# A two-attention transformer layer on eight cores: another order of chunks and another rule in the list schedule

### Which function is being tuned?

```python
x = x + latent_attention(layernorm(x))   # 8 heads of 128, 2 key groups, latent width 32, causal
x = x + ffn(layernorm(x))                # fp4_linear: gate, up (256 -> 704), down (704 -> 256)
x = x + rotary_attention(layernorm(x))   # 16 heads of 16, one key head, causal, biases
x = x + ffn(layernorm(x))                # the same weights again

def fp4_linear(x, w):                    # both operands rounded to FP4 in blocks of 16
    return einsum('bsk,nk->bsn', fp4_quant_dequant(x), fp4_quant_dequant(w))
def ffn(x):
    return fp4_linear(silu(fp4_linear(x, w_gate)) * fp4_linear(x, w_up), w_down)
```

### Which lines change?

The order of chunks is changed in both attentions, the weights of the feed-forward are loaded behind the second stack of queries instead of the third, and some estimated durations are a little longer. In the list schedule, each engine's next job was the one that could begin first, with the length of the path behind it only breaking ties; now it is the one with the longest path behind it among those that can begin within `patience` ns of the first (100 in the latent stage, 50 in the rotary stage). Among the engines, the job that begins first is placed first, as before.

```diff
-WEIGHTS_AFTER = 2
+WEIGHTS_AFTER = 1
...
-PLACES = (1, 3, 0, 2)
-LATENT_PLACES = (0, 1, 3, 2)
+PLACES = (2, 3, 1, 0)
+LATENT_PLACES = (0, 1, 2, 3)
...
-LATENT = Attention(..., T, 3, 4, 2, LATENT_PLACES)
-ROTARY = Attention(..., OWN, 4, 4, CHUNKS, PLACES)
+LATENT = Attention(..., T, 3, 4, 2, LATENT_PLACES, 100)
+ROTARY = Attention(..., OWN, 4, 4, CHUNKS, PLACES, 50)
...
-            best = {}
+            first, could = {}, {}
             for name, n in heads.items():
...
                 begins = max(at, free[engine])
                 rank = -tail[key]
-                found = (begins, rank, at, name, where)
-                if engine not in best or found < best[engine]:
-                    best[engine] = found
-            if not best:
+                could.setdefault(engine, []).append((rank, begins, at, name, where))
+                first[engine] = min(first.get(engine, begins), begins)
+            if not first:
...
-            begins, rank, at, name, where = min(best.values())
+            taken = [min(of for of in found if of[1] <= first[engine] + self.patience) for engine, found in could.items()]
+            begins, rank, at, name, where = min((begins, rank, at, name, where) for rank, begins, at, name, where in taken)
...
-            p.job("piece", "PE", piece, max(120, w * 0.44), ...)
+            p.job("piece", "PE", piece, max(120, w * 0.458), ...)
...
-        p.job("scores", "PE", ("scores", u, k, bank), max(120, fills * 0.45) + 50 * masked,
+        p.job("scores", "PE", ("scores", u, k, bank), max(120, fills * 0.46) + 85 * masked,
```

More of the change, by code:

```diff
@@ L61, with __init__ @@
 class Attention:
-    def __init__(self, name, heads, dim, dt, parts, pairs, kv_groups, value_cols, scale, queries, slots, probs_slots, buffers, places):
+    def __init__(self, name, heads, dim, dt, parts, pairs, kv_groups, value_cols, scale, queries, slots, probs_slots, buffers, places, patience):
         self.name, self.heads, self.dim, self.dt, self.parts, self.pairs = name, heads, dim, dt, parts, pairs
@@ L74, in __init__ @@
         self.slots, self.probs_slots, self.buffers = slots, probs_slots, buffers
-        self.chunk_order = list(places)
+        self.chunk_order, self.patience = list(places), patience
         self.sums_apart = value_cols == 32
@@ L116, in pieces @@
         return found
-PLACES = (1, 3, 0, 2)
-LATENT_PLACES = (0, 1, 3, 2)
-LATENT = Attention("latent", 8, 32, F32R, 2, [(0, 0), (1, 0), (0, 1)], 2, 32, 128 ** -0.5, T, 3, 4, 2, LATENT_PLACES)
-ROTARY = Attention("rotary", 16, 16, BF16, 3, [(0, 0), (0, 1), (0, 2), (1, 0), (1, 1), (2, 0)], 1, 16, 0.25, OWN, 4, 4, CHUNKS, PLACES)
+PLACES = (2, 3, 1, 0)
+LATENT_PLACES = (0, 1, 2, 3)
+LATENT = Attention("latent", 8, 32, F32R, 2, [(0, 0), (1, 0), (0, 1)], 2, 32, 128 ** -0.5, T, 3, 4, 2, LATENT_PLACES, 100)
+ROTARY = Attention("rotary", 16, 16, BF16, 3, [(0, 0), (0, 1), (0, 2), (1, 0), (1, 1), (2, 0)], 1, 16, 0.25, OWN, 4, 4, CHUNKS, PLACES, 50)
 class Plan:
@@ L133, with __init__ @@
            ("ACT", "ACT"): 110, ("PE", "PE"): 0}
-    def __init__(self, slots, spare):
-        self.slots, self.spare = slots, spare
+    def __init__(self, slots, spare, patience):
+        self.slots, self.spare, self.patience = slots, spare, patience
         self.early = set()
@@ L308, in plan_latent @@
 def plan_latent(att):
-    p = Plan(att.slots, SCORE_BANKS)
+    p = Plan(att.slots, SCORE_BANKS, att.patience)
     units, steps = att.units, att.steps
@@ L388, in plan_latent @@
             w, masked = piece[4], piece[5]
-            p.job("piece", "PE", piece, max(120, w * 0.44), [("stack", c), ("stack_half", 0)] + [("stack_keys", k) for k in range(c + 1)], holds=True)
+            p.job("piece", "PE", piece, max(120, w * 0.458), [("stack", c), ("stack_half", 0)] + [("stack_keys", k) for k in range(c + 1)], holds=True)
             p.job("read", "DVE", ("from", *piece), 90 + 1.25 * w if masked else 75 + 1.02 * w, [piece] + ([("masks",)] if masked else []), frees=piece)
```

### What does the profiler show before the change?

How to read it: one execution, slowest core, us unless ns; L and a number is a source line. 1 busy time by engine, 2 the same in 40 slices (tenths; PEclk the granted TensorE clock), 3 DMA queues, 4 the chain that set the end, 5 groups by cost and what they waited for, 6 DMA issues and landing times.

```text
span 743.7 us, 13368 instructions; the slowest of 8 cores (738.0 to 743.7 us)
## 1 busy us (share of the span) xinstructions
PE 710.0 (95%) x4182; PEld 403.4 (54%) x4182; DVE 555.0 (75%) x1356; ACT 372.9 (50%) x783; POOL 297.7 (40%) x347
## 2 busy tenths in 40 slices
PE   8899999999999999999899999999999999999997
PEld 4454555554445445453677887787553333354554
DVE  2366689999999998830389999997679999832543
ACT  3423434623555656687144446555265217697711
POOL 5221036714776876978433444544220000002120
PEclk9999999999999999999999999999999999999999
DMA  8551061030000000000130000000100000000000
GB/s 235 128 128 23 18 186 34 17 87 16 1 1 2 16 2 2 16 2 15 27 56 4 1 1 1 1 1 1 30 1 1 2 16 1 1 18 23 2 28 8
DMA packets 22302, 21.50 MB, mean 29 GB/s; under 512 B 8634, under 2 KB 16828, under 8 KB 22204
## 3 DMA queue, kind: packets, MB, share of 16 engines
q1 hardware_dynamic: 20988, 18.28, 9.9%
q0 software_dynamic: 768, 1.57, 0.9%
q10 hardware_dynamic: 480, 0.79, 0.5%
HBM read 11.29 MB, written 0.62 MB: 16 GB/s over the span
## 4 chain that ended last, share of the span: by engine, by line
PE 26%; DVE 12%; issue 7%; ACT 3%; POOL 2%; POOLq 0%; ACTq 0%; DVEq 0%
PE rotary_ps_out L1732 4%; PE rotary_ps_slot L1771 3%; PE rotary_ps_scores L1714 3%; PE rotary_ps_slot L1688 3%; PE rotary_ps_scores L1771 3%; PE rotary_ps_slot L1788 3%; DVE rotary_ps_slot L2067 2%; DVE rotary_piece_max L2065 2%; ACT rotary_probs L1822 2%; DVE rotary_h_work L2134 1%; PE rotary_ps_scores L1788 1%; PE rotary_ps_slot L1751 1%; DVE rotary_h_source L2153 1%; PE rotary_ps_slot L1780 1%; PE rotary_ps_slot L1747 1%
## 5 line engine op out<-in xcount | busy, mean ns | idle before, releaser
L1210 ACT ACTIVATE latent_probs<-latent_ps_scores 128x512 f32<-128x512 f32 (+1 forms) x320 | 148.6, 540 | 121.0 <-PE latent_ps_scores L1070 70.7
L1295 POOL TENSOR_TENSOR latent_both<-latent_probs 128x512 f32<-128x512 f32 (+2 forms) x144 | 157.9, 1117 | 65.4 <-ACT latent_probs L1210 64.6
L1355 DVE TENSOR_REDUCE latent_piece_max<-latent_ps_slot 128x1 f32<-128x512 f32 x192 | 119.5, 680 | 9.1 <-PE latent_ps_slot L1024 8.8
L1024 PE MATMUL latent_ps_slot<-latent_k_stack,latent_q_stack 96*128 96x512 f32 (+3 forms) x320 | 117.2, 414 | 2.6 <-issue 1.0
L1070 PE MATMUL latent_ps_scores<-latent_q_stack,latent_k_stack 98*128 98x512 f32 (+1 forms) x320 | 109.2, 397 | 1.1 <-ACT latent_probs L1210 0.8
L1822 ACT ACTIVATE rotary_probs<-rotary_ps_scores 128x512 f32<-128x512 f32 (+3 forms) x160 | 72.1, 550 | 51.2 <-PE rotary_ps_scores L1714 41.2
L1024 PEld LDWEIGHTS latent_ps_slot<-latent_k_stack,latent_q_stack 96*128 96x128 f32 x320 | 56.2, 189 | 49.3 <-DVE latent_piece_max L1355 20.5
L1070 PEld LDWEIGHTS latent_ps_scores<-latent_q_stack,latent_k_stack 98*128 98x128 f32 x320 | 59.6, 191 | 30.5 <-ACT latent_probs L1210 17.7
L1359 DVE CUSTOM_DVE_ANT_0 latent_ps_slot<-latent_ps_slot,future_q 128x128 f32<-128x128 f32 (+3 forms) x128 | 59.5, 514 | 18.7 <-PE latent_ps_slot L1024 18.6
L1094 PE MATMUL latent_ps_out<-latent_probs,latent_v_tiles 128*32 128x512 f32 (+3 forms) x640 | 66.7, 534 | 0.6 <-ACT latent_probs L1210 0.6
L2005 POOL TENSOR_TENSOR rotary_quantized<-rotary_h_work,rotary_h_scale 128x704 f32<-128x704 f32 x20 | 29.0, 1450 | 87.9 <-DVE rotary_h_work L2134 82.1
(11 more groups left out here) (254 smaller groups left out, 1206.7 us busy)
## 6 DMA issues: line engine op xcount, KB each, us to landing
latent_q_stack<-w_gate_up_T_high SPq DMA_DIRECT2D x28, 128.0 KB, 2.4
x_tok<-in_x SPq DMA_DIRECT2D x4, 512.0 KB, 10.5
latent_q_stack<-w_gate_up_T_low SPq DMA_DIRECT2D x14, 128.0 KB, 2.4
latent_inverse_all<-latent_inverse SPq DMA_DIRECT2D x28, 64.0 KB, 2.0
latent_k_stack<-latent_k_part POOLq DMA_DIRECT2D x24, 64.0 KB, 2.0
raw_gu<-in_w_gu SPq DMA_DIRECT2D x1, 1408.0 KB, 8.8
latent_probs<-in_wqT_a SPq DMA_DIRECT2D x1, 1024.0 KB, 9.9
latent_probs<-in_wo_a SPq DMA_DIRECT2D x1, 1024.0 KB, 10.5
```

The costliest lines, as they stand in the source:

```text
L1024: nc.tensor.matmul(out[:, 0:w], stacks.q[0:MROW, u % att.ring, row * P:(row + 1) * P], stacks.k[0:MROW, g % att.kv_groups, c * CH:c * CH + ...
L1210: nc.scalar.activation(probs[:, s % att.probs_slots, bank, off:], ps_s[number % SCORE_BANKS][:, off:], ACT.Exp, scale=att.scale).then_inc( ...
L1295: nc.gpsimd.tensor_tensor(both[:, a % SUM_BUFFERS, bank, off:], probs[:, 2 * pair % att.probs_slots, bank, off:], probs[:, (2 * pair + 1) ...
L1355: nc.vector.reduce_max(piece_max[:, u, row, c:c + 1], scored, AX_X).then_inc(slot_read, 1)
```

### How long did it take before?

| | |
|---|---|
| time, median of 3 runs | 744.56 us (744.38 to 761.76) |
| the profiled execution | 745.5 us, span of its slowest core 743.7 us |
| TensorE busy | 710.0 us, 95% |
| VectorE busy | 555.0 us, 75% |
| ScalarE busy | 372.9 us, 50% |
| GpSimd busy | 297.7 us, 40% |
| VectorE, busy tenths in 40 slices of 18.6 us | 2366689999999998830389999997679999832543 |

### Did it help?

The kernel now needs 1.5% less time.

| | |
|---|---|
| time, median of 4 runs | 735.31 us (733.04 to 751.59); the kernel before beside it 746.89 us |
| ratio to before | 0.9853, interval 0.9808 to 0.9899 |
| the profiled execution | 734.88 us, span of its slowest core 733.1 us; the eight cores 720.7 to 733.1 us, before 738.0 to 743.7 us |
| TensorE, VectorE, ScalarE, GpSimd busy | 695.8, 545.3, 373.2, 296.9 us |

The kernel is 1.5% faster, 9 to 11 us of the 27 forecast.

The account below looks back on a forecast made before the run. The prediction took the kernel to wait, where the change acts, on VectorE first and the drain behind it second. From 744.6 us, -12 (latent) and -14 (rotary) gave 718.6, say 718 us, range 698 to 738.

Parts of the forecast that it names:

- a gain of over 2%: Whole kernel: the outcome of being faster by over 2%, given a chance of 0.70.
- Looking ahead by rank gives nothing beyond this: Both attention stages: choosing jobs by longest path was to add no gain beyond the latent and rotary terms.
- The latent term of -12 us: Latent stage: 25 us of weight rounding leaves VectorE's saturated stretch, longer drain costs 10; net about -15, counted as -12.
- The rotary term of -14 us: Rotary drain: chunk 0 last leaves two pairs instead of six, four fewer, 28 us; half counted, -14.
- the forecast move of a feed-forward tile: Rotary stage: the feed-forward tile of chunk 1 moves into the tail; no size of its own.
- No net term: First rotary unit: twelve feed-forward tiles needed instead of eight, offset by a larger unit filling the bubble behind the sixteenth.
- The strongest way to the other side: First rotary unit's wait for four more tiles delays attention, longer latent drain is not repaid: 758 us; chance of slower 0.08.

### Why the prediction missed the size

The change gains 1.5% (ratio 0.9853, to 735.3 us), and most of that is the rotary stage, shorter by 9 us on the median core: the new order of chunks 2, 3, 1, 0 together with the rule by rank (take the job with the longest path behind it among those that can begin soon) cuts the drain between the last score piece and the last value product from 52.4 to 34.9 us. The latent stage could have given 10 us, as it did on the one core whose clock stayed up, and gave 4.5 on the median core, because the clock fell on seven of eight cores behind an idle time of TensorE of 1.86 us. With eight products without use in that gap the kernel took 728.9 us. On core 6, the slowest of both profiled executions, 4.5 us came from the latent stage and 6.1 us from the rotary stage.

Forecast was 718 us with a range of 698 to 738. The time lies in the range, but the gain is 9 to 11 us and not 27, and a gain of over 2%, held to be likely, did not come. That the time lies in the range is in part luck: the sum was made of the orders and the early load, with the rule at nothing, and a kernel of just these took 757.2 us.

- **"Looking ahead by rank gives nothing beyond this": wrong, and the largest miss.** With the patience at 0 and all else as changed, the kernel took 757.2 us, slower than before. Some 10 of these 22 us are put down to the early load of the weights, which cost that much with the old orders and no rule, and nothing under the rule. The orders without the rule gain nothing: with the old orders, patience 0, and the same load and durations it was 755.6 us. With the old orders and the rule it was 742.0 us. Given the early load, the rule ends the latent stage 14 us earlier with either order (367.1 to 353.5, 367.9 to 353.6). In the rotary stage the two gain only together: behind the last piece nine pairs of value products are left with the new order alone, ten with the rule alone as before the change, seven with both; the drain is 46.8, 52.5 and 34.9 us. With both, more pairs run while pieces are still read.
- **The latent term of -12 us: mis-sized.** It was 25 us of weight rounding leaving the stretch in which VectorE is full, less 10 us for a longer drain. It came to -4.5 us on the median core (358.0 to 353.5), and on core 6 the two parts can be seen: the drain grew by 8.8 us, nearly as forecast, and the last piece came 13.3 us earlier instead of 25. There the rounding in 120 to 320 us fell from 37.6 to 24.7 us. Of that, 6.2 us ran ahead of 120 us, none ran in the idle tail, and 7.0 us are a rounding that took less time. That the last piece came earlier because of this is an inference. The early load was not needed for it: with the load put back late, the rule put 7.7 and 9.3 us of the rounding on two cores into the tail behind 320 us, and the kernel took 738.2 us, hardly other. VectorE was also less full than read, 34.92 of 40 us in 280 to 320. On the one core whose clock stayed up the last pieces came 18.4 us earlier and the stage ended 9.5 us earlier.
- **The clock: in no term.** Rank counts paths of dependence, not who waits for a buffer; so VectorE went on with pieces for 6.6 us before the one operation that frees the first score bank. TensorE idled 1.86 us, and in 40 to 80 us the mean granted clock fell to 0.83 or 0.87 on seven cores: on core 6 it was 0.50 (1.2 GHz) from 64 to 76 us, and right behind the gap the first scores took 0.94 us instead of 0.52. With the gap filled it stayed at 1.00 (2.4 GHz) on all eight, and the latent stage ended at 347.9 instead of 353.5 us. The Trainium skill, "TensorE: Matmul & The Clock Gate", sections "What you observe" and "What's actually happening", says that activity releases a throttle and that the moment varies from run to run. That is said of the rise of the clock; what differs here between cores of one execution is whether it falls at all behind equal gaps.
- **The rotary term of -14 us: right in kind, too large, and its rows misread.** Six pairs of the last chunk were to become two, four fewer at 7.0 us, 28 us, of which half was counted. But the drain holds pairs of other chunks too: ten became seven, and it shrank by 17.5 us, 5.8 for each. The 7.0 us came from rows that left out pairs: the last six ran from 668.54 to 699.98 us on that core, in steps of 6.3 us. Against the 17.5 us stand 4.4 us for a later last piece and 4.4 us for a longer tail, so the stage is 8.7 us shorter on a core whose clock stayed up. The tail grows with the new order also without the rule (45.2 us on the median core, 40.6 with the old order), as the forecast move of a feed-forward tile into it would have it.
- **"No net term" for waiting for twelve feed-forward tiles: not what happened.** Before, the pieces began only with the end of the sixteenth tile (526.3 and 526.5 us on core 0), so eight tiles were not what they waited for. Now they begin 7.5 us earlier in the stage, the feed-forward beside them ends later (175.2 us into the stage instead of 167.3), and the last piece comes 4.4 us later. Which part of the change does this was not tried apart. On the slowest core the clock also fell to 0.79 in 480 to 520 us, behind a gap of 2.11 us that stands on all cores, and the feed-forward stretch took 183.1 us against 175 to 179 on the other seven. No kernel with that gap filled was run.
- **The early load of the weights: counted as a gain.** Alone in the kernel before it costs 1.5%: the first row maxima land up to 8.6 us after their issue, behind 2.1 MB of weights, instead of 3.7, and TensorE stands 4.3 us ahead of the first scores. Under the rule by rank that cost does not show (latent end 353.5 us with the early load, 357.5 with the late one, with the clock down on seven and on five cores).

The strongest way to the other side, a longer latent drain not repaid and attention delayed by four tiles, did not happen: the drain came (8.8 us) and was repaid, and the rotary pieces began earlier in their stage and not later, though the last came 4.4 us later.

### What carries over to other kernels?

A list schedule that ranks by the longest path should count the release of a buffer as an edge too: here an operation with a short tail held the bank that the whole next phase waited for. Judge a new schedule by the granted clock of every core as well as by its length, since here the latent stage ended 4 to 13 us later on cores whose clock fell behind a gap of under 2 us than on cores of the same execution whose clock stayed up. Before a bulk load is moved earlier, look for the small transfer behind it in the same queue that somebody waits for.

### What did the runs show of the hardware?

The clock's fall behind a gap is not the same on all cores of one execution: with one program and a gap of 1.86 to 1.88 us, it fell on seven cores of eight in the changed kernel and on five of eight with the load put back late. Once down, it stayed at 0.50 for 12 us or more on core 6, with TensorE busy all the time (64 to 76 and 498 to 512 us). In the profiled executions the cores of the changed kernel spread over 12.4 us (720.7 to 733.1) and those of before over 5.7 us, and the slowest core sets the time; in two other executions of the changed kernel it was 8.3 and 9.2 us, and in others of the one before between 3.5 and 9.9 us, so a wider spread is not shown.

An 8 KB transfer that lands in 1.8 us in the median took up to 8.6 us with 2.1 MB issued 5.7 us ahead of it.
